# Masking the scores of a chunked recurrence on GpSimd, from a copy that ScalarE makes

## The chip, the cores and the metric

The kernel runs on one core of one Trainium2 chip. A core has five engines that run their own instruction streams and meet through semaphores: TensorE (PE; its weight loads are listed apart as PEld), VectorE (DVE), ScalarE (ACT), GpSimd (POOL) and SyncE (SP), which here only starts DMAs. TensorE runs at one of two granted clocks, 1.2 or 2.4 GHz; the profile gives the granted share as PEclk, 0.50 or 1.00. The metric is device time in microseconds. The kernel before took 2558.38 us, the median of 3 runs (2556.68 to 2562.55).

## The reference

Two transformer blocks on 2 sequences of 1024 tokens and 512 features, each block an attention-like part and a feed-forward part with a layer norm behind each. The change lies in the attention part of the second block, a linear layer trained while the sequence is read (chunks of 16 tokens, 16 heads of 32 features). For each chunk, with the state `S` of a head:

```
kh = ki @ S                                   # what the state says of the keys
kh_hat, rstd = norm of kh over its features
g  = w*kh_hat + b - (vi - ki);  gw = g*w
v_new = (gw - mean(gw) - kh_hat*mean(gw*kh_hat)) * rstd
A  = tril(qi @ ki.T) * eta
o  = qi + ln(qi @ S - A @ v_new)
S  = S - (ki*eta).T @ v_new
```

A chunk needs the state that the chunk before left. 64 chunks follow one another, and the two sequences and 16 heads are worked on side by side.

## The kernel before, in words

`build` runs seven stages one after the other, with a barrier of all engines between them: a gated recurrence, projections with a mixture of low-rank experts, `ttt_recurrence`, the output of the attention, shared experts, routed experts, a last norm. Only `ttt_recurrence` is touched.

In it the 16 heads stand in 4 groups of 4, and the groups in two halves, h = 0 and 1, of two groups each. 128 partitions hold 2 sequences x 4 heads x 16 tokens (or, for the contraction over features, 4 heads x 32 features). STEPS is 64. A half-step (n, h) is step n of half h; while one half waits on its chain, the other half is worked on. Each engine has its instructions written out in one fixed order, and each instruction waits on a semaphore counter of what it needs.

TensorE, per half-step (n, h), in this order: `keys_corrected(n+1, h)` (L1522) adds the masked key scores times the update `u` to the keys' products; `state_updated(n, h)` (L1532) adds the update to the state's accumulator and waits for `ub`; `queries_corrected(n, h)` (L1540) does the same for the query output; `keys_times_state` (L1492) and `queries_times_state` (L1501) start the next products of the other half; `prepare(n+1, h)` (L1512; L1515 in the last step, which has half the columns) multiplies the keys with the next keys and queries: these are the scores, 128 x 256 for a half, left in the accumulator bank `bA[h]`.

VectorE carries the long elementwise chain from the keys' products to `u` (L1375 to L1431) for the two halves in turn. Among these instructions stands the masking: `masked` (L1435) reads the 256 columns of `bA[h]`, multiplies them with a mask (ones for the key scores, the causal mask for the query scores) and writes `scores` to SBUF. It stands between the product `p` (L1415) and its sum `r2` (L1419).

ScalarE, per half-step: the square of the keys' products (L1325), a square root (L1327), the copy of the state to SBUF (L1334), the copy of the query output (L1341). GpSimd has one instruction per half-step: `by_sequence` (L1308) spreads `u` over the two sequences into `ub`, which `state_updated` needs:

```
def by_sequence(n, h):
    pool.wait_ge(done["u"][h], n + 1)
    nc.gpsimd.tensor_tensor(ub[n % 2][:, heads(h)], ...)
for n in range(STEPS):
    for h in range(HALVES):
        if n + 1 < STEPS:
            by_sequence(n, h)
```

`scores` and the accumulators `bA` have one buffer per half, `u` and `ub` have two by the parity of the step. Ahead of the first step PE multiplies matrices of zeros that nothing reads (`unread`, L1546). SP loads keys, queries and goals by tiles of 8 chunks into two buffers, and stores the query output behind each tile.

Of the kernel before, what the change touches and what calls it, by code (L numbers as in the profile page):

```python
# [6 lines left out]
ALU = mybir.AluOpType  # L7
# [6 lines left out]
P = 128  # L14
# [1138 lines left out]
def ttt_recurrence(nc, K, bank, a):  # L1153
# [5 lines left out]
    STEPS, FIRST = ST * NI, 4  # L1159
    ph = Phase(nc, "ttt")  # L1160
    HALVES, G = 2, KC
    GH = G // HALVES
    bS, bQ, bH, bA = bank[0:2], bank[2:4], bank[4:6], bank[6:8]
    R64 = HG * TTT
    mask, seq = ph.sb("mask", [P, 2 * R64]), ph.sb("seq", [P, 2])
    w_row, w2 = ph.sb("w_row", [P, G, DH]), ph.sb("w2", [P, G, DH])
# [3 lines left out]
    te = ph.sb2("te", [P, ST, G, DH + 1])  # L1170
    qh = ph.sb2("qh", [P, ST, G, DH])
    S = ph.sb("S", [P, G, B, DH])
    scores = ph.sb("scores", [P, G, 2 * R64])
    u, ub = ph.sb2("u", [P, G, DH]), ph.sb2("ub", [P, G, B, DH])
    sq, xw, v1, t, hat, gw, p, q, v2 = (ph.sb(f"{k}", [P, G, DH]) for k in ("sq", "xw", "v1", "t", "hat", "gw", "p", "q", "v2"))
    eps = ph.sb("eps", [P, 1])
    s2, sd, rs, r1, r2, re = (ph.sb(k, [P, HALVES, GH]) for k in ("s2", "sd", "rs", "r1", "r2", "re"))
    s = {n: nc.alloc_semaphore(name=f"ttt_{n}") for n in ("consts", "first", "keys0", "goals0", "zero", "still", "eps", "w2", "s0")}
    done = {n: [nc.alloc_semaphore(name=f"ttt_{n}{h}") for h in range(HALVES)] for n in (
        "S", "KH", "KS", "QS", "AK", "sq", "s2", "sd", "xw", "r1", "v1", "rs", "re",  # L1180
        "t", "hat", "gw", "p", "r2", "q", "v2", "u", "ub", "scores", "SU", "AU", "qh")}
    cleared, in_KQ, in_kk, in_te, qh_out = ([nc.alloc_semaphore(name=f"ttt_{n}{f}") for f in range(2)] for n in ("cleared", "in_KQ", "in_kk", "in_te", "qh_out"))

    def place(n):
        return n // ST % 2, n % ST
# [13 lines left out]
    def heads(h):  # L1199
        return slice(h * GH, (h + 1) * GH)  # L1200
# [11 lines left out]
    def goals_of_head(i, b, j):  # L1212
        src = rows("te", i)[b * P:(b + 1) * P, :].rearrange("(n t) (j e) -> j t n e", t=TTT, j=HG)
        return te[i % 2][of_head(b, j)].rearrange("t n g e -> t n (g e)"), src[j]

    def steps_of(i, k, b, steps):
        name, width = ("ks", "qs")[k], G * R64
        src = rows(name, i)[b * P:(b + 1) * P, steps.start * width:steps.stop * width].rearrange("p (n w) -> p n w", w=width)
        return KQ[i % 2][:, b, steps.start + k:steps.stop + k, k].rearrange("p n g t -> p n (g t)"), src
# [4 lines left out]
    def steps_landed(n):  # L1224
        f, turn = n // ST % 2, n // (2 * ST)
        return in_KQ[f], 16 * (6 * turn + (6 if n // ST + 1 < NI else 4))
# [5 lines left out]
    def keys_of_head(i, b, j):  # L1232
        keys_src = a["kk"][(i * B + b) * R64:(i * B + b + 1) * R64, :].rearrange("(j t) (n d) -> j t n d", j=HG, d=DH)
        return kk[i % 2][of_head(b, j), :, :, j].rearrange("t n g d -> t (n g) d"), keys_src[j]

    with nc.Block() as block:
# [57 lines left out]
        @block.gpsimd  # L1294
        def _(pool):
            for j in range(HG):
                pool.dma_start(*goals_of_head(0, 1, j)).then_inc(s["goals0"], 16)
            pool.wait_ge(cleared[0], 1)
            for b in range(B):
                for j in range(HG):  # L1300
                    pool.dma_start(*keys_of_head(0, b, j)).then_inc(s["keys0"], 16)
            nc.gpsimd.memset(kk[1][:], 0.0).then_inc(cleared[1], 1)

            pool.wait_ge(s["consts"], 16 * 3)

            def by_sequence(n, h):
                pool.wait_ge(done["u"][h], n + 1)
                nc.gpsimd.tensor_tensor(ub[n % 2][:, heads(h)], u[n % 2][:, heads(h)].unsqueeze(2).to_broadcast([P, GH, B, DH]),  # L1308
                                        seq[:].unsqueeze(1).unsqueeze(3).to_broadcast([P, GH, B, DH]), ALU.mult).then_inc(done["ub"][h], 1)

            for n in range(STEPS):
                for h in range(HALVES):
                    if n + 1 < STEPS:
                        by_sequence(n, h)

        @block.scalar
        def _(act):
            for k in range(2):
                for b in range(B):
                    act.dma_start(*steps_of(0, k, b, slice(0, FIRST + 1 - k))).then_inc(s["first"], 16)  # L1320
            nc.scalar.preload_act_table_set("sqrt_and_others")

            def deviation(n, h):
                act.wait_ge(done["KH"][h], n + 1)
                nc.scalar.activation(sq[:, heads(h)].rearrange("p g e -> p (g e)"), bH[h][:, 0:GH * DH], ACT.Square).then_inc(done["sq"][h], 1)  # L1325
                act.wait_ge(done["s2"][h], n + 1)
                nc.scalar.activation(sd[:, h], s2[:, h], ACT.Sqrt, scale=1.0 / DH, bias=eps[:, 0:1]).then_inc(done["sd"][h], 1)  # L1327

            def state(n, h):
                if n:  # L1330
                    act.wait_ge(done["SU"][h], n)
                else:
                    act.wait_ge(s["s0"], HALVES)
                nc.scalar.copy(S[:, heads(h)].rearrange("p g b e -> p (g b e)"), bS[h][:, 0:GH * B * DH]).then_inc(done["S"][h], 1)  # L1334

            def result(n, h):
                f, r = place(n)
                act.wait_ge(done["AU"][h], n + 1)
                if r == 0 and n >= 2 * ST:
                    act.wait_ge(qh_out[f], 16 * 8 * (n // (2 * ST)))  # L1340
                nc.scalar.copy(qh[f][:, r, heads(h)].rearrange("p g e -> p (g e)"), bQ[h][:, 0:GH * DH]).then_inc(done["qh"][h], 1)  # L1341

            for h in range(HALVES):
                state(0, h)
            act.wait_ge(s["eps"], 1)
            for h in range(HALVES):
                deviation(0, h)
            for n in range(STEPS):
                for h in range(HALVES):
                    if n + 1 < STEPS:  # L1350
                        deviation(n + 1, h)
                        state(n + 1, h)
                    result(n, h)

        @block.vector
        def _(dve):
# [73 lines left out]
                dve.wait_ge(done["v2"][h], n + 1)  # L1430
                nc.vector.tensor_tensor(u[n % 2][:, heads(h)], v2[:, heads(h)], over_e(re[:, h]), ALU.mult).then_inc(done["u"][h], 1)  # L1431

            def masked(n, h):
                dve.wait_ge(done["AK"][h], n + 1)
                nc.vector.tensor_tensor(scores[:, heads(h)], bA[h][:, 0:GH * 2 * R64].rearrange("p (g n) -> p g n", g=GH),  # L1435
                                        mask[:].unsqueeze(1).to_broadcast([P, GH, 2 * R64]), ALU.mult).then_inc(done["scores"][h], 1)

            def first_of(n, h):
                squares_summed(n, h)
                weighted(n, h)  # L1440
# [6 lines left out]
            def both(n, h, m, k):  # L1447
                to_goal(n, h)
                rates(n, h)
                along_keys(n, h)  # L1450
                masked(n, h)
                along_summed(n, h)
                if m < STEPS:
                    squares_summed(m, k)
                projected(n, h)
                if m < STEPS:
                    weighted(m, k)
                taken_off(n, h)
                if m < STEPS:
                    weighted_summed(m, k)  # L1460
                update(n, h)
                if m < STEPS:
                    weighted_centred(m, k)
                    inverse(m, k)
                    keys_normed(m, k)
                    weighted_normed(m, k)
# [7 lines left out]
        def _(pe):  # L1474
# [3 lines left out]
            def of(h):  # L1478
                return range(h * GH, (h + 1) * GH)
# [25 lines left out]
            def prepare(n, h):  # L1505
                if n == FIRST:
                    pe.wait_ge(*steps_landed(n))
                for g in of(h):
                    for b in range(B):
                        out = bA[h][half(b), column(g, 2 * R64)]  # L1510
                        if n + 1 < STEPS:
                            last = pe.matmul(out.rearrange("p (k n) -> p k n", k=2), keys(n, g, b), next_keys_and_queries(n, g, b),  # L1512
                                             start=True, stop=True, skip_group_check=True)
                        else:
                            last = pe.matmul(out[:, R64:], keys(n, g, b), queries(n, g, b), start=True, stop=True, skip_group_check=True)  # L1515
                last.then_inc(done["AK"][h], 1)
# [1124 lines left out]
```

## Time and profile before

| | |
|---|---|
| median of 3 runs | 2558.38 us |
| the profiled execution's own time | 2564.78 us |
| its span, first to last instruction | 2563.0 us |
| granted TensorE clock over the span | 0.925 |
| PE busy | 2202.2 us, 86% |
| DVE busy | 1570.0 us, 61% |
| ACT busy | 1117.1 us, 44% |
| POOL busy | 915.8 us, 36% |

The profiled execution is one execution, 6.40 us longer than the median. The page lists busy time over the whole span, in which each of the seven stages has limits of its own. Instructions of the recurrence run from about 801 to 1114 us. In a timeline row stand the start, the duration, the engine, the line, the operation, output and inputs, the shape, the count of merged instructions, and in brackets the idle time of the engine just ahead with what ended it. Matmuls are pipelined and their ends are modelled, so that the start of one group overlaps the end of the one before.

### The profile page before, as it was taken

What the parts mean: (1) busy time and instruction counts of PE and PEld (TensorE: products, weight loads), DVE (VectorE), ACT (ScalarE), POOL (GpSimd) and SP (SyncE); (2) the same over time, 40 slices, a digit from 0 to 9 for tenths busy, and PEclk for the clock granted to TensorE, in tenths of its full rate; (3) what the DMA queues carried; (4) which work ended last, traced back from release to release, by engine and by line L of the source; (5) the groups of instructions that cost most, each with busy time, mean ns of one, the idle gap of its engine ahead of it and who ended that gap; (6) DMA issues with size and microseconds to landing.
All of it is one profiled execution on the core that took longest, in us unless ns stands there. A gap on an engine that the chain in (4) does not pass through costs nothing. (4 is left out here: it accounts for less than half of the span.)

```text
span 2563.0 us, 58212 instructions
## 1 busy us (share of the span) xinstructions
PE 2202.2 (86%) x22743; PEld 1873.7 (73%) x22743; DVE 1570.0 (61%) x4450; ACT 1117.1 (44%) x2296; POOL 915.8 (36%) x802
## 2 busy tenths in 40 slices
PE   7999992899987999946689958999999999999920
PEld 6777772777766888834467748999998899999920
DVE  4445543565544999979666425565655565665658
ACT  4334432466661333324411105555555555555523
POOL 0000000122222111135202766566666566666621
PEclk9999995899987999979999978999999999999965
DMA  2110113355458476534300013423345423424157
GB/s 110 40 40 27 40 32 124 112 198 202 181 201 184 113 176 182 111 117 164 130 33 1 1 29 111 139 74 137 106 156 199 175 79 135 137 76 135 39 192 277
DMA packets 180907, 302.21 MB, mean 118 GB/s; under 512 B 63289, under 2 KB 123449, under 8 KB 170077
## 3 DMA queue, kind: packets, MB, share of 16 engines
q1 hardware_dynamic: 131869, 180.39, 21.8%
q0 software_dynamic: 44864, 116.20, 13.6%
q10 hardware_dynamic: 3984, 2.98, 0.5%
q8 instruction: 132, 2.16, 0.4%
q14 instruction: 58, 0.48, 0.1%
HBM read 298.56 MB, written 106.27 MB: 158 GB/s over the span
## 5 line engine op out<-in xcount | busy, mean ns | idle before, releaser
L91 PE MATMUL bank<-routed_xh,routed_guh 128*128 128x256 f32 (+1 forms) x1536 | 439.1, 286 | 29.7 <-DVE routed_xl L2346 29.6
L92 PE MATMUL bank<-routed_xh,routed_gul 128*128 128x256 f32 (+1 forms) x1536 | 438.6, 286 | 0.0
L93 PE MATMUL bank<-routed_xl,routed_guh 128*128 128x256 f32 (+1 forms) x1536 | 436.3, 284 | 0.0
L2380 DVE TENSOR_TENSOR routed_gul<-routed_guf,routed_guh 128x2816 fp32r<-128x2816 f32 x64 | 197.9, 3093 | 252.4 <-ACT routed_guh L2323 252.4
L91 PEld LDWEIGHTS bank<-routed_xh,routed_guh 128*128 128x128 f32 (+1 forms) x1536 | 281.9, 184 | 37.7 <-issue 35.2
L2264 POOL DMA_INDIRECT routed_x<-mid_x,routed_xi x132 | 279.1, 2114 | 56.3 <-issue 53.8
L93 PEld LDWEIGHTS bank<-routed_xl,routed_guh 128*128 128x128 f32 (+1 forms) x1536 | 283.5, 185 | 0.0
L92 PEld LDWEIGHTS bank<-routed_xh,routed_gul 128*128 128x128 f32 (+1 forms) x1536 | 281.8, 183 | 2.1
L2273 POOL DMA_INDIRECT mid_y<-routed_y,routed_yi x132 | 138.2, 1047 | 246.1 <-ACT routed_y L2339 223.6
L2333 ACT CAST routed_ih<-routed_sil 128x256 fp32r<-128x256 f32 (+1 forms) x192 | 77.9, 406 | 238.9 <-DVE routed_sil L2385 238.9
L2323 ACT CAST routed_guh<-routed_guf 128x2816 fp32r<-128x2816 f32 x64 | 163.4, 2554 | 36.6 <-DMA routed_guf<-in_GU,routed_wi 29.8
L2062 POOL DMA_INDIRECT mid_slots<-moe_pair,moe_slot x96 | 99.5, 1036 | 174.0 <-DVE moe_slot L1989 145.1
L91 PE MATMUL bank<-routed_dnh,routed_ih 128*128 128x512 f32 (+1 forms) x384 | 157.0, 409 | 0.0
L92 PE MATMUL bank<-routed_dnh,routed_il 128*128 128x512 f32 (+1 forms) x384 | 151.0, 393 | 0.0
L93 PE MATMUL bank<-routed_dnl,routed_ih 128*128 128x512 f32 (+1 forms) x384 | 150.4, 392 | 0.0
L1308 POOL TENSOR_TENSOR ttt_ub<-ttt_u,ttt_seq 128x128 f32<-128x128 f32 x126 | 50.2, 399 | 272.1 <-DVE ttt_u L1431 272.1
L325 POOL TENSOR_TENSOR gla_xt<-gla_xt,gla_shift 128x512 f32<-128x512 f32 x16 | 20.2, 1264 | 340.2 <-DMA gla_xt<-in_x 318.7
L2391 DVE TENSOR_TENSOR routed_il<-routed_sil,routed_ih 128x256 fp32r<-128x256 f32 (+1 forms) x192 | 83.1, 433 | 60.4 <-ACT routed_ih L2333 60.4
L2388 DVE TENSOR_TENSOR routed_dnl<-routed_dnf,routed_dnh 128x1536 fp32r<-128x1536 f32 x64 | 112.2, 1753 | 4.3 <-ACT routed_dnh L2331 4.3
L2339 ACT COPY routed_y<-bank 128x512 f32<-128x512 f32 x128 | 74.2, 588 | 86.8 <-PE bank L93 86.8
L2346 DVE TENSOR_TENSOR routed_xl<-bank,routed_xh 128x512 fp32r<-128x512 f32 x130 | 83.8, 686 | 34.8 <-ACT routed_xh L2310 34.8
L2268 POOL DMA_INDIRECT routed_guf<-in_GU,routed_wi x66 | 88.0, 1334 | 20.1 <-issue 20.1
(465 smaller groups left out, 5853.0 us busy)
## 6 DMA issues: line engine op xcount, KB each, us to landing
last_y<-mid_y SPq DMA_DIRECT2D x16, 1536.0 KB, 9.7
mid_ks<-ffn_kT SPq DMA_DIRECT2D x16, 1024.0 KB
mid_qs<-ffn_qT SPq DMA_DIRECT2D x16, 1024.0 KB
ttt_KQ<-mid_ks SPq DMA_DIRECT2D x14, 1024.0 KB, 9.4
ttt_KQ<-mid_qs SPq DMA_DIRECT2D x14, 1024.0 KB, 10.9
mid_te<-ffn_te SPq DMA_DIRECT2D x16, 264.0 KB, 4.1
gla_xT<-in_xT SPq DMA_DIRECT2D x16, 256.0 KB, 3.3
gla_xt<-in_x SPq DMA_DIRECT2D x16, 256.0 KB, 2.9
```

What stands on the lines that cost most here:

```text
L91: pe.matmul(out, hi(c), whi(c), start=start and c == 0, stop=False, skip_group_check=True)
L92: pe.matmul(out, lo(c), whi(c), start=False, stop=False, skip_group_check=True)
L93: last = pe.matmul(out, hi(c), wlo(c), start=False, stop=stop and c == n - 1, skip_group_check=True)
L2062: nc.gpsimd.indirect_dma_start(a["slots"], bass.IndirectOffsetOnAxis(ap=slot6[:, n, j:j + 1], axis=0), pair[:, n, j], None).then_inc(given ...
L2264: nc.gpsimd.indirect_dma_start(x[q][:, h], None, a["x3"], bass.IndirectOffsetOnAxis(ap=xi[q][:, h:h + 1], axis=0)).then_inc(x_in[q], 16)
L2268: nc.gpsimd.indirect_dma_start(dst[q][:], None, a[src], bass.IndirectOffsetOnAxis(ap=wi[q][:], axis=0), bounds_check=NR - 1, oob_is_err=Fa ...
L2273: nc.gpsimd.indirect_dma_start(a["y"], bass.IndirectOffsetOnAxis(ap=yi[q][:, h:h + 1], axis=0), y[q][:, h], None, bounds_check=B * L * TOP ...
L2323: nc.scalar.copy(guh[q][:].rearrange("p a c n -> p (a c n)"), guf[q][:]).then_inc(s["guh"].sem, 1)
L2346: last = nc.vector.tensor_tensor(xl[q][:, c].rearrange("p c t -> p (c t)"), t_bank[k][:], xh[q][:, c].bitcast(F32).rearrange("p c t -> p ( ...
L2380: nc.vector.tensor_tensor(gul[q][:].rearrange("p a c n -> p (a c n)"), guf[q][:], guh[q][:].bitcast(F32).rearrange("p a c n -> p (a c n)") ...
L2388: nc.vector.tensor_tensor(dnl[r][:].rearrange("p c n -> p (c n)"), dnf[r][:], dnh[r][:].bitcast(F32).rearrange("p c n -> p (c n)"), ALU.su ...
L2391: nc.vector.tensor_tensor(il[r][0:m, c], sil[k][0:m], ih[r][0:m, c].bitcast(F32), ALU.subtract).then_inc(s["il"].sem, 1)
```

## The change

`masked` leaves VectorE. ScalarE copies the raw scores from the accumulator to a new SBUF tile `raw` (`unmasked`), and GpSimd multiplies `raw` with the mask into `scores`. On ScalarE the copy is the last instruction of a half-step, behind the copy of the query output. On GpSimd `masked(n+1, h)` stands behind `by_sequence(n, h)` and ahead of the next half-step's `by_sequence`. It waits for the copy, and for the last readers of `scores` (`KH`, `AU`). `prepare` now waits until the scores of the step before have been copied.

```
-    scores = ph.sb("scores", [P, G, 2 * R64])
+    scores, raw = ph.sb("scores", [P, G, 2 * R64]), ph.sb("raw", [P, G, 2 * R64])
...
GpSimd
+            def masked(n, h):
+                pool.wait_ge(done["raw"][h], n + 1)
+                if n:
+                    pool.wait_ge(done["KH"][h], n + 1)
+                    pool.wait_ge(done["AU"][h], n)
+                nc.gpsimd.tensor_tensor(scores[:, heads(h)], raw[:, heads(h)], mask[:].unsqueeze(1).to_broadcast([P, GH, 2 * R64]),
+                                        ALU.mult).then_inc(done["scores"][h], 1)
+
+            pool.wait_ge(s["w2"], 1)
+            for h in range(HALVES):
+                masked(0, h)
             for n in range(STEPS):
                 for h in range(HALVES):
                     if n + 1 < STEPS:
                         by_sequence(n, h)
+                        masked(n + 1, h)
...
ScalarE
+            def unmasked(n, h):
+                act.wait_ge(done["AK"][h], n + 1)
+                if n:
+                    act.wait_ge(done["scores"][h], n)
+                nc.scalar.copy(raw[:, heads(h)].rearrange("p g n -> p (g n)"), bA[h][:, 0:GH * 2 * R64]).then_inc(done["raw"][h], 1)
...
+            for h in range(HALVES):
+                unmasked(0, h)
             for n in range(STEPS):
                 for h in range(HALVES):
                     if n + 1 < STEPS:
                         deviation(n + 1, h)
                         state(n + 1, h)
                     result(n, h)
+                    if n + 1 < STEPS:
+                        unmasked(n + 1, h)
...
VectorE
-            def masked(n, h):
-                dve.wait_ge(done["AK"][h], n + 1)
-                nc.vector.tensor_tensor(scores[:, heads(h)], bA[h][:, 0:GH * 2 * R64].rearrange("p (g n) -> p g n", g=GH),
-                                        mask[:].unsqueeze(1).to_broadcast([P, GH, 2 * R64]), ALU.mult).then_inc(done["scores"][h], 1)
...
                 along_keys(n, h)
-                masked(n, h)
                 along_summed(n, h)
...
TensorE
             def prepare(n, h):
                 if n == FIRST:
                     pe.wait_ge(*steps_landed(n))
+                if n:
+                    pe.wait_ge(done["raw"][h], n)
```

## Rows read from the trace of the kernel before

**Rows 1.** The --windows view: busy us (and instructions) by engine, PEclk, DMA share, GB/s.
```profile
832.00:1088.00 256.00, 255.01 (x4752) 218.59 (x4752) 247.64 (x1618) 84.96 (x432) 42.99 (x108) 1.00 0.60 146
801.60:806.60 5.00, 5.00 (x53) 4.62 (x52) 3.14 (x21) 1.04 (x4) 0.17 (x1) 0.50 1.13 285
1106.00:1110.30 4.30, 4.21 (x82) 3.56 (x79) 4.16 (x28) 1.47 (x8) 0.80 (x2) 1.00 0.01 4
1110.40:1111.80 1.40, 1.40 (x26) 1.28 (x24) 1.36 (x11) 0.56 (x3) 0.00 (x0) 0.50 0.00 0
1152.00:1248.00 96.00, 63.41 (x276) 41.89 (x276) 93.39 (x179) 47.73 (x101) 47.90 (x36) 1.00 0.47 156
```

**Rows 2.** Instructions of tile ttt_u: durations in ns, min/median/max, first and last start.
```profile
L1522 PE MATMUL bank<-ttt_u,ttt_scores x1008: 219/219/240, 812.2 to 1109.1; 64*64 64x32 f32 x168
L1308 POOL TENSOR_TENSOR ttt_ub<-ttt_u,ttt_seq x126: 393/399/401, 806.4 to 1109.0; 128x128 f32<-128x128 f32 x126
```

**Rows 3.** The timeline of one half-step, four engines, 952.0 to 954.7 us.
```profile
952.17 0.40 POOL L1308 TENSOR_TENSOR ttt_ub<-ttt_u,ttt_seq 128x128 f32<-128x128 f32 x1 [1.97 <-DVE ttt_u L1431]
...
952.62 0.66 PE L1532 MATMUL bank<-ttt_ub,ttt_kk 128*128 128x64 f32 x4
...
953.13 0.42 DVE L1435 TENSOR_TENSOR ttt_scores<-bank,ttt_mask 128x256 f32<-128x256 f32 x1
...
953.21 0.42 PE L1540 MATMUL bank<-ttt_u,ttt_scores 64*64 64x32 f32 x8
953.46 0.21 DVE L1419 TENSOR_REDUCE ttt_r<-ttt_p 128x2 f32<-128x64 f32 x1
...
953.56 0.42 PE L1492 MATMUL bank<-ttt_S,ttt_KQ 128*64 128x32 f32 x8
...
953.82 0.41 PE L1501 MATMUL bank<-ttt_S,ttt_KQ 128*64 128x32 f32 x8
...
954.05 0.64 PE L1512 MATMUL bank<-ttt_KQ 128*64 128x128 f32 x8
...
954.18 0.21 ACT L1341 COPY ttt_qh<-bank 128x64 f32<-128x64 f32 x1
954.24 0.22 DVE L1431 TENSOR_TENSOR ttt_u<-ttt_v,ttt_re 128x64 f32<-128x64 f32 x1
...
954.54 0.40 POOL L1308 TENSOR_TENSOR ttt_ub<-ttt_u,ttt_seq 128x128 f32<-128x128 f32 x1 [1.97 <-DVE ttt_u L1431]
954.62 0.20 PEld L1522 LDWEIGHTS bank<-ttt_u,ttt_scores 64*64 64x64 f32 x4 [0.17 <-DVE ttt_u L1431]
```

**Rows 4.** Groups of ACT by line and form: busy us, mean ns, idle before.
```profile
L2339 ACT COPY routed_y<-bank 128x512 f32<-128x512 f32 x128 | 74.2, 588 | 86.8 <-PE bank L93 86.8
L1334 ACT COPY ttt_S<-bank 128x128 f32<-128x128 f32 x128 | 31.4, 246 | 0.0
```

**Rows 5.** Groups of POOL by line and form: busy us, mean ns, idle before.
```profile
L1662 POOL TENSOR_TENSOR out_qg<-out_qg,out_sg 128x512 f32<-128x512 f32 x16 | 23.5, 1472 | 1.3
L833 POOL TENSOR_TENSOR ffn_te<-ffn_te,ffn_tm 128x512 f32<-128x512 f32 x16 | 16.8, 1049 | 55.7 <-DVE ffn_tm L1036 55.7
```

**Rows 6.** The timeline of the recurrence's first and last matmuls, PEclk 0.50 (and an ACT row).
```profile
804.80 1.12 PE L1512 MATMUL bank<-ttt_KQ 128*64 128x128 f32 x8
...
1110.36 0.64 PE L1501 MATMUL bank<-ttt_S,ttt_KQ 128*64 128x32 f32 x8
1110.81 0.67 PE L1515 MATMUL bank<-ttt_KQ 128*64 128x64 f32 x8
1111.42 0.64 PE L1540 MATMUL bank<-ttt_u,ttt_scores 64*64 64x32 f32 x8
1111.99 0.64 PE L1501 MATMUL bank<-ttt_S,ttt_KQ 128*64 128x32 f32 x8
...
1112.11 0.21 ACT L1341 COPY ttt_qh<-bank 128x64 f32<-128x64 f32 x1 [0.91 <-PE bank L1540]
```

More of the change, by code:

```diff
@@ L1180, in ttt_recurrence @@
         "S", "KH", "KS", "QS", "AK", "sq", "s2", "sd", "xw", "r1", "v1", "rs", "re",
-        "t", "hat", "gw", "p", "r2", "q", "v2", "u", "ub", "scores", "SU", "AU", "qh")}
+        "t", "hat", "gw", "p", "r2", "q", "v2", "u", "ub", "raw", "scores", "SU", "AU", "qh")}
     cleared, in_KQ, in_kk, in_te, qh_out = ([nc.alloc_semaphore(name=f"ttt_{n}{f}") for f in range(2)] for n in ("cleared", "in_KQ", "in_kk", "in_te", "qh_out"))
```

## The prediction

> **What bounds the kernel now.** I read the busy time by stretch first, then one half-step of the recurrence in order of time, then who waits for whom in it. In the middle of the recurrence, 832 to 1088 us, PE is busy 255.0 of 256 us at the full clock (1.00, 2.4 GHz) and DVE 247.6; ACT and POOL have 85.0 and 43.0 [rows 1]. So two engines are nearly full together. A half-step takes 2.37 us: the first and the last start of L1522 are 812.2 and 1109.1 us, the last 0.15 us into its group, with 126 groups of 8, hence (1109.1 - 0.15 - 812.2)/125 [rows 2]; the two starts of L1308, 952.17 and 954.54, give the same [rows 3]. In the timeline PE has only 0.17 us of idle, waiting for DVE's `u`: L1522's load starts at 954.62, `u` ended at 954.46, and the last matmul of `prepare` is over at 954.05 + 0.64 = 954.69 [rows 3]. The reader is to see two things there. DVE gives L1435 a slot of 0.33 us (953.13 to 953.46), and that is what the change frees. And `prepare`, whose scores are to be copied and masked, comes last in PE's half-step, 0.23 us *behind* the end of the next half's `u`.
>
> **What the change removes.** 0.33 us of DVE per half-step. If nothing else moved, PE's 0.17 us of idle would be all that could be won, since PE is full beyond it: 0.17 x 126 = 21 us.
>
> **What it adds to the path.** POOL works in order. `masked(n+1, h)` now stands behind `by_sequence(n, h)` and ahead of the next half's `by_sequence`. It waits for ACT's copy, the copy for `prepare(n+1, h)`, and `prepare` comes on PE behind `state_updated(n, h)`, which waits for the `by_sequence` just done. Behind the waiting mask is queued the next `by_sequence`, and for its `ub` waits PE's `state_updated`, with the rest of PE's half-step behind it in PE's order. That closes a loop: ub, PE from L1532 to the end of `prepare`, copy, mask, next ub. Before, ub started 0.08 us after `u`, whatever `prepare` did [rows 3]. Now a half-step cannot be shorter than the loop. Its terms:
>
> - PE, starts of L1532, L1540, L1492, L1501, L1512 and its end: 0.59 + 0.35 + 0.26 + 0.23 + 0.64 = 2.07 us at 2.4 GHz [rows 3].
> - PE's end to ACT: 1112.06 to 1112.11, 0.05 [rows 6].
> - The copy of 128x256 from the bank. ACT copies 128x128 in 0.246 and 128x512 in 0.588 [rows 4]; a line between them gives 0.246 + 0.342/3 = 0.36. These two rows are also its bounds. ACT is free by then: its last work, L1341, ends at 954.39, ahead of 954.69 [rows 3].
> - ACT to POOL: no such row; DVE to POOL is 954.46 to 954.54, 0.08 [rows 3].
> - The mask on POOL, 128x256 and two inputs. 128x128 takes 0.399 [rows 2], 128x512 1.049 to 1.472 [rows 5]; lines from the first to the latter two give 0.62 and 0.76. I take 0.66, nearer to the lower, for the row of 128x128 was itself taken in this stage beside a full DVE. Bounds 0.40 and 1.47.
> - ub 0.40, to PE 0.05 (952.57 to 952.62) [rows 3].
>
> The Trainium skill, "GPSIMD Engine Reference", section 3.1, gives 4497 ns for a two-input GpSimd operation of 2048 elements per partition, an estimate of 0.56 us for 256; the rows of 128x512 (1.05 to 1.47 for an estimate of 1.12) bear that scale out. By it the sum below would be 0.10 x 126 = 13 us less.
>
> At 2.4 GHz the loop is 2.07 + 0.05 + 0.36 + 0.08 + 0.66 + 0.40 + 0.05 = 3.67 us, against 2.37: 1.30 more, 1.30 x 126 = 164 us.
>
> **The clock.** With a loop of 3.67 us PE stands idle for about a third of it: its own work is the former 2.37. Whether the granted clock stays at 2.4 GHz under that pattern no row shows directly, and two rows come near. Against it: at the recurrence's end, up to 1110.3 us, PE was busy 4.21 of 4.30 us with these same small matmuls, only that `prepare` had half its columns (L1515) and one L1492 was missing, and the clock went from 1.00 to 0.50 at 1110.4 [rows 1]. A half-step slightly thinner than usual was followed by the low clock; the changed half-step is a third thinner. And at the beginning, 801.6 to 806.6 us, these matmuls ran back to back at 0.50 without the clock rising [rows 1]. For it: from 1152 to 1248 us PE is busy 63.4 of 96 us, the same two thirds, at 1.00, though with wide matmuls [rows 1]. I go by the rows of the same matmuls: the clock falls to 1.2 GHz early in the recurrence and stays there.
>
> Price at 1.2 GHz [rows 6]: L1540 to the next group 0.57 (1111.42 to 1111.99), L1501 to `prepare` 0.45 (1110.36 to 1110.81), `prepare` 1.12 (804.80). For L1532 and L1492 no clean row: double their pitch, 1.18 and 0.52. Sum 3.84 us in place of 2.07. Bounds: all five at the smallest ratio seen, 0.57/0.35 = 1.6, give 3.3; all doubled 4.1. The rest of the loop isn't PE's and keeps 1.60. Loop 5.44 us, 3.07 more than before, x 126 = 387 us.
>
> **What hides, and what doesn't count.** Of DVE's gain nothing is left on the path: `u` is ready long before POOL gets to it, for its chain needs L1522, which PE issues early, while it waits for ub. ACT's other instructions (square, root, state copy) wait for things that precede `prepare`. `prepare`'s new wait is for a copy one step old: free. The two masks of step 0 and their copies lie beside PE's 22 unread matmuls. POOL's DMA issues and its memset come earlier. No DMA is moved; loads and stores get more time per half-step. At the end one copy and one mask come ahead of the last L1540, about 1 us, left out.
>
> **Sum.** 2564.8 (the profiled execution) + 387 = 2952; it is 6.4 us above the median of the runs, so I forecast 2945 for the median. The likeliest case's own range comes from the PE term (3.3 to 4.1), copy 0.33 to 0.40 and mask 0.60 to 0.76: loops of 4.8 to 5.9 us, 2865 to 3005. At the far bounds (copy 0.25 and mask 0.40 with PE 3.3; 0.59, 1.47 and 4.1) it would be 4.5 and 6.7 us, 2830 and 3105.
>
> **Rivals.**
> *The loop, but the clock stays.* 2564.8 + 164 - 6.4 = 2722; with copy and mask at their low bounds (0.25 and 0.40) the loop is 3.30 and the time 2675. For it speaks the stage at 1152 us, against it the fall at 1110.4 us.
> *The loop, with the clock going up and down.* Half of the half-steps at either level: (2945 + 2722)/2 = 2834. At 801.6 to 806.6 us nothing rose in 5 us of the denser pattern, which speaks against it. The Trainium skill, "TensorE: Matmul & The Clock Gate", section "A second HAM failure mode: psum-queue depth-cycling", says that brief idle times of PE between groups of matmuls, often enough, make the clock go back and forth between its two levels. By that rule the time would be this one; the fall at 1110.4 us agrees with its first half, and no row here shows a return under such a pattern.
> *Faster: the mask is in time.* One mechanism at one place, POOL's wait for the copy: if `prepare` ended early enough, POOL would sit in no wait, DVE would lose 0.33 us per half-step and PE its 0.17 us of idle: 2558.4 - 21 = 2537. POOL itself has room, 0.40 + 0.66 = 1.06 of 2.37 us. The point from which it decides: `prepare` has to end 0.05 + 0.36 + 0.08 + 0.66 - 0.08 = 1.07 us before `u` does. It ends 0.23 us after [rows 3], and even with copy and mask at no cost the loop has 2.07 + 0.05 + 0.08 + 0.40 + 0.05 = 2.65 us, more than 2.37. So only an order on the engines other than the written one would bring it about.
>
> **How the numbers follow.** Low clock throughout 0.72; full clock 0.16; mixed 0.07; in time 0.03; remainder (something in between, within the bound) 0.02. The range from 2680 to 3010 takes in the second and third cases and most of the first, and leaves out the ends: about 0.87 of the weight minus the first case's tails, some 0.85. The measurement can tell 0.2%, 5 us, from no change: faster 0.03, same 0.02, slower 0.95.
>
> **What will show it.** In the changed kernel's timeline: a POOL multiplication of 0.66 us between two ub, released by ACT's copy of 0.36, which is released by L1512's successor; L1532's idle time ended by POOL; L1522 no longer waiting for DVE; a half-step of 5.4 us (3.7 if the clock stays); PEclk 0.50 from shortly after 813 us. DVE busy 42 us less in sum. Wrong would be: ub starting right after `u`; a half-step under 2.65 us; the clock back at 1.00 for long stretches.

## The result and the profile after

The changed kernel takes 2915.73 us (median of 8 runs, 2904.91 to 2918.70), the kernel before 2558.45 us (median of 8): 1.1393 times as long, 95% interval 1.1372 to 1.1414. That is 357 us slower. The forecast was 2945 us, with a range of 2680 to 3010.

First the changed kernel's view by stretch, the recurrence's beginning and its main part (busy us by PE, PEld, DVE, ACT and POOL, then PEclk, DMA share, GB/s):

```profile
807.00:812.00 5.00, 4.17 (x72) 3.42 (x68) 3.72 (x25) 2.11 (x9) 1.08 (x2) 1.00 1.14 296
812.00:814.60 2.60, 1.32 (x33) 1.04 (x29) 1.71 (x9) 1.00 (x4) 1.08 (x2) 1.00 0.58 60
814.60:1454.00 639.40, 508.90 (x5386) 430.09 (x5386) 284.20 (x1718) 167.65 (x612) 131.65 (x244) 0.50 0.24 59
```

Where [rows 1] showed PE at 255 of 256 us and DVE at 248, no engine is full any more: PE has 80% of its stretch, DVE 44%. That is what a loop through several engines looks like in a table of busy times. And the granted clock is 1.00 up to 814.6 us and 0.50 from there to the end.

Who waits for whom in the recurrence (total us, times, longest):

```profile
POOL ttt_scores L1316 <- ACT ttt_raw L1359: 504.5, 122, 4.2
...
ACT ttt_raw L1359 <- PE bank L1530: 205.4, 122, 1.7
...
PE bank L1550 <- POOL ttt_ub L1308: 130.7, 122, 1.3
```

Read in a circle: GpSimd's mask waits for ScalarE's copy, the copy for PE's scores (L1530 is `prepare`, formerly L1512), and PE's state update (L1550, formerly L1532) for GpSimd's ub. GpSimd no longer waits for VectorE's `u`.

One half-step of it in the timeline, to be held against [rows 3]:

```profile
1001.02 0.37 ACT L1359 COPY ttt_raw<-bank 128x256 f32<-128x256 f32 x1 [1.69 <-PE bank L1530]
1001.47 0.72 POOL L1316 TENSOR_TENSOR ttt_scores<-ttt_raw,ttt_mask 128x256 f32<-128x256 f32 x1 [4.14 <-ACT ttt_raw L1359]
...
1002.15 0.40 POOL L1308 TENSOR_TENSOR ttt_ub<-ttt_u,ttt_seq 128x128 f32<-128x128 f32 x1
...
1002.60 1.12 PE L1550 MATMUL bank<-ttt_ub,ttt_kk 128*128 128x64 f32 x4 [1.06 <-POOL ttt_ub L1308]
...
1003.65 0.64 PE L1558 MATMUL bank<-ttt_u,ttt_scores 64*64 64x32 f32 x8
...
1004.22 0.64 PE L1508 MATMUL bank<-ttt_S,ttt_KQ 128*64 128x32 f32 x8
...
1004.66 0.62 PE L1517 MATMUL bank<-ttt_S,ttt_KQ 128*64 128x32 f32 x8
...
1005.09 1.10 PE L1530 MATMUL bank<-ttt_KQ 128*64 128x128 f32 x8
...
1006.24 0.37 ACT L1359 COPY ttt_raw<-bank 128x256 f32<-128x256 f32 x1 [1.69 <-PE bank L1530]
```

The reader is to follow the chain down the rows: copy, mask, ub, PE's five groups, next copy. From copy to copy it takes 1006.24 - 1001.02 = 5.22 us, against 2.37 before. ub starts straight behind the mask, without idle time in brackets: `u` has long been there. 2.85 us for each of the 126 half-steps make 359 us, and 357 were measured.

### The profile page after: what moved, and what is told of

It is laid out like the page before. It is cut to its first block and busy times, and to the rows that moved or that the text cites. A ratio compares the mean times of both kernels' runs of the same rounds, so it can differ in the third digit from the quotient of the medians.

```text
span 2900.5 us, 58594 instructions
## 1 busy us (share of the span) xinstructions
PE 2410.2 (83%) x22743; PEld 2046.1 (71%) x22743; DVE 1572.3 (54%) x4322; ACT 1189.8 (41%) x2424; POOL 999.6 (34%) x930
## 5 line engine op out<-in xcount | busy, mean ns | idle before, releaser
L1316 POOL TENSOR_TENSOR ttt_scores<-ttt_raw,ttt_mask 128x256 f32<-128x256 f32 x128 | 92.4, 722 | 541.4 <-ACT ttt_raw L1359 541.4
L1550 PE MATMUL bank<-ttt_ub,ttt_kk 128*128 128x64 f32 x504 | 139.3, 432 | 133.7 <-POOL ttt_ub L1308 133.7
L1397 DVE TENSOR_REDUCE ttt_s<-ttt_sq 128x2 f32<-128x64 f32 x128 | 28.2, 221 | 369.1 <-ACT ttt_sq L1337 369.1
L1550 PEld LDWEIGHTS bank<-ttt_ub,ttt_kk 128*128 128x128 f32 x504 | 116.2, 320 | 150.1 <-POOL ttt_ub L1308 131.5
L1530 PE MATMUL bank<-ttt_KQ 128*64 128x128 f32 x1008 | 137.8, 427 | 0.0
L1359 ACT COPY ttt_raw<-bank 128x256 f32<-128x256 f32 x128 | 47.6, 372 | 210.0 <-PE bank L1530 207.9
```

Of the source, the lines that this page charges most:

```text
L1316: nc.gpsimd.tensor_tensor(scores[:, heads(h)], raw[:, heads(h)], mask[:].unsqueeze(1).to_broadcast([P, GH, 2 * R64]), ALU.mult).then_inc(d ...
L1550: last = pe.matmul(bS[h][:, column(g, B * DH)], kk[f][:, r, g].rearrange("p j d -> p (j d)"), ub[n % 2][:, g].rearrange("p b e -> p (b e)" ...
```

## The experiments

Theory 1 is that of the forecast: a loop through GpSimd's order, and on top of it the low clock that PE's idle time brings. Against it stand the added work itself (the copy, the multiplication beside VectorE, `prepare`'s new wait) and, on the other side, the loop or the clock alone. The line numbers shift a little from kernel to kernel; operation, tile and shape tell which instruction a row is.

**The mask one place later.**

```
                     if n + 1 < STEPS:
                         by_sequence(n, h)
-                        masked(n + 1, h)
+                        if n + h:
+                            masked(n + h, 1 - h)
+            masked(STEPS - 1, 1)
```

> The changed kernel with one difference: on GpSimd each mask stands one place later, behind the next half's ub. Theory 1 (a loop through GpSimd's order, and the low clock that follows from PE's idle time): the loop is open, ub starts 0.08 us after u again, the half-step goes back to PE's own 2.2 to 2.37 us, PEclk 1.00, and the time is 2537 to 2560 us, at or a little under the kernel before. Theory 2 (the added work itself costs: ScalarE's copy of 0.37 us, GpSimd's 0.72 us beside VectorE, or the new wait of prepare): all of that is still there, so the time stays near 2916, over 2800 at the least.

Measured: six executions, two at 2587 and 2589 us and four from 2627 to 2650, median 2630; they scatter too much for an interval. Even by the longest, 266 us of the 357 are gone by moving one instruction past another: the loop, with what hangs on it, is shown as the main cause. But 2537 to 2560 was missed; 26 to 89 us over the kernel before (2560.7 us on the same chip) remain, and they have another cause. The profile, taken from the execution of 2589 us, has three parts:

```profile
832.00:960.00 128.00, 128.00 (x2406) 1.00 0.59 145
966.00:1088.00 122.00, 116.44 (x2066) 1.00 0.60 149
1094.00:1140.00 46.00, 46.00 (x508) 0.50 0.01 2
```

Up to 960 us PE is full (PE's busy us, PEclk) and a half-step takes 2.35 us. Then PE has gaps, at 2.60 us per half-step, and from 1094 us the clock is low, at 4.09. Against 2.37 us, some 49 half-steps of the second kind and 11 of the third, less the gain in the first, make about 29 us; this execution was 28 us over the kernel before. The four longer executions had a mean granted clock of 0.89 to 0.90 over the whole kernel, against 0.92 in the two short ones, which fits an earlier fall; only this one has a trace. The switch from the first part to the second stands in the timeline of this kernel, with a row of either side:

```profile
957.60 0.73 POOL L1316 TENSOR_TENSOR ttt_scores<-ttt_raw,ttt_mask 128x256 f32<-128x256 f32 x1 [0.53 <-ACT ttt_raw L1361]
...
958.01 0.41 DVE L1447 TENSOR_TENSOR ttt_q<-ttt_hat,ttt_r 128x64 f32<-128x64 f32 x1
...
962.29 0.72 POOL L1316 TENSOR_TENSOR ttt_scores<-ttt_raw,ttt_mask 128x256 f32<-128x256 f32 x1 [0.53 <-ACT ttt_raw L1361]
962.42 0.67 DVE L1439 TENSOR_TENSOR ttt_p<-ttt_gw,ttt_hat 128x64 f32<-128x64 f32 x1
...
1001.07 0.72 POOL L1316 TENSOR_TENSOR ttt_scores<-ttt_raw,ttt_mask 128x256 f32<-128x256 f32 x1
...
1001.21 0.67 DVE L1431 TENSOR_TENSOR ttt_gw<-ttt_t,ttt_te 128x64 f32<-128x64 f32 x1
```

Products of VectorE that take 0.22 us elsewhere take 0.41 and 0.67 here, and each ends 0.08 or 0.09 us behind the end of GpSimd's mask (958.42 and 958.33; 963.09 and 963.01; 1001.88 and 1001.79). Which product is hit depends on the phase between the two engines. While it is `q`, its 0.19 us cost PE nothing. Once it is `gw`, early in the chain, 0.44 us are lost there and the 0.19 of `q` are won back: 0.25 us net of a chain that has nothing to spare, and the half-step grew by just that, from 2.35 to 2.60. It also stays so: from then on the mask starts straight behind ub (1001.07 has no idle time in brackets), hence at a fixed time after `u`, and `gw`, which follows `u` on VectorE, meets it in every half-step. That VectorE is held up by GpSimd's reads was a new theory, tested below.

**The copy alone.** GpSimd has only ub; VectorE masks at its old place, but from `raw`.

```
-                        masked(n + 1, h)          # GpSimd
...
+            def masked(n, h):                     # VectorE
+                dve.wait_ge(done["raw"][h], n + 1)
+                nc.vector.tensor_tensor(scores[:, heads(h)], raw[:, heads(h)], ...)
```

> ScalarE's copy alone: GpSimd has only ub, and VectorE masks at its old place, but from raw in SBUF. Theory 1: the copy stands on no path, VectorE keeps its slot, PE stays full: 2550 to 2570 us, PEclk 1.00. Theory 2 with the copy as the cost: 0.37 us x 126 = 47 us over the kernel before, about 2605; with prepare's wait for the copy as the cost, about the same or more.

Measured: 2559.38 us, ratio 0.9999 (0.9977 to 1.0021). In this kernel the copy and `prepare`'s wait for it cost nothing that can be measured.

**PE filled while it waits.**

```
                         keys_corrected(n + 1, h)
+                        unread(bS[h], D - GH * B * DH, 6)
                         state_updated(n, h)
```

> The changed kernel, with 6 unread matmuls of 384 columns on PE behind each keys_corrected, where PE idles 1.1 to 1.3 us waiting for ub. They compute nothing that is read. Theory 1: the loop stays, the clock does not: PEclk 1.00, half-step 3.67 to 3.75 us, (3.70 - 2.37) x 126 = 168 us over the kernel before, about 2726 (2710 to 2745). Rival (the loop alone makes the time, the clock has no price of its own): near 2916. If the clock stays at 0.50 in spite of them, the 6 take some 1.9 us and delay L1550: about 3030.

Measured: 2729.9 us, ratio 1.067 (1.0625 to 1.0714), 169 us over the 2560.7 us of the kernel before on the same chip; 2726 had been worked out. PE's busy us and clock, and the half-step:

```profile
832.00:1230.00 398.00, 391.63 (x5352) 1.00 0.38 93
```
```profile
952.92 1.33 PE L1564 MATMUL bank<-ttt_still 128*128 128x384 f32 x6
954.29 0.66 PE L1550 MATMUL bank<-ttt_ub,ttt_kk 128*128 128x64 f32 x4
...
956.63 1.34 PE L1564 MATMUL bank<-ttt_still 128*128 128x384 f32 x6
```

From L1564 to L1564 it is 3.71 us at clock 1.00. This kernel does more work than the changed one and is 186 us faster. So the 357 us fall into two parts: 169 us are the loop at the full clock, 186 us the clock, and the remaining 2 are within the scatter. What it is in the added matmuls that keeps the clock up, the run does not tell.

**The mask twice.** Each mask is multiplied first into a spare tile, then into `scores`.

> The changed kernel with every mask multiplied twice on GpSimd, first into a spare tile. Theory 1: each microsecond of GpSimd between prepare and the next ub is on the loop: (0.72 + 0.05) x 126 = 97 us over the changed kernel, about 3013, half-step 5.99 us. Rival (GpSimd's work is hidden beside a slow PE and the clock alone makes the time): 2916, no change.

Measured: 3012.55 us, ratio 1.1783 (1.1736 to 1.183): 97 us over the changed kernel, as worked out. The two masks start 0.80 us apart, with ub straight behind them:

```profile
1004.83 0.72 POOL L1317 TENSOR_TENSOR ttt_spare<-ttt_raw,ttt_mask 128x256 f32<-128x256 f32 x1 [4.20 <-ACT ttt_raw L1363]
1005.63 0.72 POOL L1320 TENSOR_TENSOR ttt_scores<-ttt_raw,ttt_mask 128x256 f32<-128x256 f32 x1
1006.32 0.40 POOL L1309 TENSOR_TENSOR ttt_ub<-ttt_u,ttt_seq 128x128 f32<-128x128 f32 x1
```

GpSimd's 0.72 us stand on the path with their full length, even while PE runs at half its clock.

**A product on GpSimd that nobody needs, in the kernel before.**

```
                 nc.gpsimd.tensor_tensor(ub[n % 2][:, heads(h)], ...).then_inc(done["ub"][h], 1)
+                if n:
+                    pool.wait_ge(done["spare"][h], n)
+                nc.gpsimd.tensor_tensor(spare[:, h]..., mask..., mask..., ALU.mult).then_inc(done["spare"][h], 1)
```

> The kernel before, with one multiplication of 128x256 on GpSimd behind each ub, mask times mask into a spare tile that nothing reads. Nothing waits for it but the next ub, which has 1.97 us to spare. Theory A (a GpSimd operation that reads SBUF holds up VectorE's operations with two inputs from SBUF, as the 0.40 to 0.67 us of single products beside the late mask suggest): one or two of VectorE's products are stretched by 0.2 to 0.45 us in each half-step, on a chain with nothing to spare, so 25 to 57 us over the kernel before at the full clock, 2585 to 2620, and more if the clock falls. Theory B (nothing held up; the late mask costs by ScalarE's copy ahead of the square): no change, 2550 to 2570.

Measured: 2755.09 us, ratio 1.0762 (1.073 to 1.0794). Two stretches, and two rows at the full clock:

```profile
828.00:868.00 40.00, 37.33 (x666) 30.48 (x664) 38.83 (x228) 11.85 (x61) 14.89 (x30) 1.00 0.23 49
880.00:1280.00 400.00, 400.00 (x4312) 343.46 (x4311) 270.39 (x1469) 97.41 (x392) 97.24 (x196) 0.50 0.33 79
```
```profile
826.35 0.63 POOL L1314 TENSOR_TENSOR ttt_spare<-ttt_mask 128x256 f32<-128x256 f32 x1
...
826.54 0.52 DVE L1412 TENSOR_TENSOR ttt_gw<-ttt_t,ttt_te 128x64 f32<-128x64 f32 x1
```

`gw`, both of whose inputs lie in SBUF, takes 0.52 us, ending 0.08 us behind the product. The half-step is 2.67 us then (ub at 823.32 and 825.99), 0.30 more than before, inside the 0.2 to 0.45 named. That alone would be 38 us; the rest of the 192 us came with the clock, which went to 0.50 in 868 to 876 us. From then on a half-step takes 4.09 us.

**A memset in its place.** The same with `nc.gpsimd.memset(spare[:, h], 0.0)` of 768 columns.

> The same with a memset of 128x768 in place of the multiplication: about as long on GpSimd (0.66 us, by 3.53 us for 4096 columns), but it reads nothing. Theory A: VectorE is not held up, 2550 to 2570. Rival (any GpSimd work beside VectorE holds it up): 2585 to 2620, as with the product.

Measured: 2562.5 us, ratio 1.0002 (0.9985 to 1.002). The memset takes 0.74 us, longer than the product, and `gw` runs in the middle of it:

```profile
950.63 0.74 POOL L1314 MEMSET ttt_spare<- 128x768 f32 x1
950.85 0.23 DVE L1412 TENSOR_TENSOR ttt_gw<-ttt_t,ttt_te 128x64 f32<-128x64 f32 x1
```

So neither GpSimd's being busy nor its writing to SBUF holds VectorE up. What the product has and the memset lacks is its reads of SBUF (and the multiplication itself, which these two runs do not part from them). The Trainium skill, "SBUF — State Buffer", section "Who interferes with whom", puts it on the reads: a VectorE instruction with two SBUF inputs contends with a GpSimd instruction that reads SBUF, not with one that only writes it. These two runs agree, 0.52 against 0.23 us.

**Only the query half masked, on GpSimd, at the later place.** ScalarE copies into `scores` itself; the key half's mask is all ones.

```
+                nc.gpsimd.tensor_tensor(scores[:, heads(h), R64:], scores[:, heads(h), R64:],
+                                        mask[:, R64:].unsqueeze(1).to_broadcast([P, GH, R64]), ALU.mult)...
```

> The late mask (behind the next half's ub), but only on the 128 query columns per half that need it: ScalarE copies all 256 into scores, GpSimd multiplies half of them in place. GpSimd's operation goes from 0.72 to about 0.40 us. If GpSimd's time beside VectorE is what the late mask still costs, half of that goes: 2545 to 2600, less spread, the clock kept. If ScalarE's copy ahead of the square is the cost, it stays near 2590 to 2650.

Measured: 2555.11 us, ratio 0.9982 (0.9966 to 0.9998). The instruction takes 0.455 us, `q` beside it 0.24 in place of the 0.41 of the first experiment, and the clock stays:

```profile
951.92 0.46 POOL L1313 TENSOR_TENSOR ttt_scores<-ttt_scores,ttt_mask 128x128 f32<-128x128 f32 x1 [0.80 <-ACT ttt_scores L1359]
...
952.21 0.24 DVE L1445 TENSOR_TENSOR ttt_q<-ttt_hat,ttt_r 128x64 f32<-128x64 f32 x1
```

This is the fastest version tried, by 0.2%, at the edge of what can be told.

**Only the query half masked, on VectorE.** The same copy, and VectorE multiplies half of it in place at the old place.

> No GpSimd: ScalarE copies all 256 columns into scores, VectorE multiplies in place only the 128 that need it, at the old place. VectorE's slot goes from 0.33 to about 0.20 us, PE has 0.17 us of idle to give: at best 0.13 x 126 = 16 us under the kernel before, 2542 (2538 to 2560), PEclk 1.00. If something else than VectorE sets the half-step there, no change.

Measured: 2560.99 us, ratio 0.9988 (0.9973 to 1.0002): no change, although VectorE has time to spare now. The weight loads tell why, here and in the version just above. Here are `u`, the end of `prepare` (L1524) and the load and matmuls that need `u`:

```profile
950.20 0.21 DVE L1441 TENSOR_TENSOR ttt_u<-ttt_v,ttt_re 128x64 f32<-128x64 f32 x1
...
950.46 0.64 PE L1524 MATMUL bank<-ttt_KQ 128*64 128x128 f32 x8
...
951.03 0.31 PEld L1534 LDWEIGHTS bank<-ttt_u,ttt_scores 64*64 64x64 f32 x8 [0.17 <-issue]
951.03 0.42 PE L1534 MATMUL bank<-ttt_u,ttt_scores 64*64 64x32 f32 x8
```

`u` is ready at 950.41, 0.62 us ahead of the load that needs it, and still the load has 0.17 us of idle ahead of it, now put down to "issue". In [rows 3] the same 0.17 us was put down to VectorE's `u`. It is the weight load's own: it is there with `u` early or late, and it is 0.33 us at the low clock. And it is no idle time of the matmuls, whose row has none in brackets.

## Why the prediction was right, and where it missed

*The loop.* Right in its parts and its place. The waits after are the circle that was named, and its last turn at 2.4 GHz, before the clock fell, fits too:

```profile
810.34 0.40 POOL L1308 TENSOR_TENSOR ttt_ub<-ttt_u,ttt_seq 128x128 f32<-128x128 f32 x1
...
810.88 0.63 PE L1550 MATMUL bank<-ttt_ub,ttt_kk 128*128 128x64 f32 x4 [0.82 <-POOL ttt_ub L1308]
...
814.10 0.40 POOL L1308 TENSOR_TENSOR ttt_ub<-ttt_u,ttt_seq 128x128 f32<-128x128 f32 x1
...
814.55 1.01 PE L1550 MATMUL bank<-ttt_ub,ttt_kk 128*128 128x64 f32 x4 [1.28 <-POOL ttt_ub L1308]
```

From ub to ub it is 3.76 us, from L1550 to L1550 3.67, and 3.71 in the run with PE filled; 3.67 had been worked out.

*The clock.* It fell at 814.6 us, after two slow half-steps, and stayed low for the 639 us to the end, as forecast. The run with PE filled gives its price, 186 us, by itself; the forecast's sums had 164 us for the loop and 223 for the clock, and 169 and 186 were measured. Choosing the low clock was a judgement between two rows that spoke for either (0.72 against 0.16), and the reason given, that a slightly thinner half-step was enough, was borne out later: the unneeded product (2.67 us) was followed by the fall within some 60 us, the late mask (2.60 us) only after 130. The rival with a full clock (2722) describes that run (2729.9), not the change. The rival in which the clock goes up and down did not come about: there is one fall and no return. The Trainium skill, "TensorE: Matmul & The Clock Gate", section "A second HAM failure mode: psum-queue depth-cycling", tells of such a back and forth; the rows of this recurrence show the fall and no return.

*The sizes.* 2945 was 29 us too much, and it is the term of PE at 1.2 GHz that was too large:

| term, us | forecast | measured |
|---|---|---|
| L1550 (doubled for want of a row) | 1.18 | 1.05 |
| L1558 | 0.57 | 0.57 |
| L1508 (doubled) | 0.52 | 0.44 |
| L1517 | 0.45 | 0.43 |
| L1530 | 1.12 | 1.10 |
| copy | 0.36 | 0.37 |
| mask, to the start of ub | 0.66 | 0.68 |
| ub and three hand-overs | 0.58 | 0.58 |
| loop | 5.44 | 5.22 |

The two doubled terms were 0.21 us too long together, 26 us over 126 half-steps. The terms with a row at 1.2 GHz are right within 0.02 us. The mask itself takes 0.722 us, between the two lines drawn, but the next instruction on GpSimd starts 0.04 us before it ends. The estimate of 0.56 us from the figure of the Trainium skill ("GPSIMD Engine Reference", section 3.1) was further off than the 0.66 from the rows of this kernel; 0.72 was measured.

*The step that failed.* "PE's 0.17 us of idle would be all that could be won" rested on the releaser printed beside it, and on taking idle time of the weight loads for idle time of PE. [rows 1] spoke against it: PE busy 255.01 of 256 us leaves 0.01 us in each of 108 half-steps, not 0.17. The two versions that unload VectorE show what there was to win: the half-step went from 2.37 to 2.35 us, 3 to 4 us in all, not 21. So the rival on the faster side was priced some six times too high, and its point was not enough either: with the mask in time (the first experiment) the kernel is still slower than before. What it lacked is the hold-up between GpSimd's reads and VectorE, which the forecast did not have at all. In the changed kernel itself that hold-up is there (`q` and the next product take 0.29 and 0.30 us), but off the path, as VectorE idles.

*A sign that did not come.* VectorE's busy time was to fall by 42 us in sum. Over the recurrence it went from 294.9 us (800 to 1115 us) to 293.2 (800 to 1457). Some 0.15 us per half-step, 19 us, are the two held products just named, against 0.22 us each in the kernel before; the rest was not taken apart. Busy time is no measure of what an engine was relieved of when the rhythm changes with it.

## What to carry to other kernels

An instruction moved to an engine with room brings its wait with it into that engine's order: ask what is queued behind it, and whether what it waits for comes later than what the queue needs next. A loop that leaves TensorE idle can cost as much through the clock as through the wait: here 186 us against 169. And an idle time whose releaser ended just before it isn't shown to be that engine's; make the releaser early and see whether the idle time goes.

## What the runs showed of the hardware

- In this recurrence a half-step that went from 2.37 to 2.67 us (the unneeded product) was followed by the fall to 0.50, and one of 2.60 us (the late mask) kept 1.00 for 130 us and then fell too. In both, PE was then busy 400 of 400 and 46 of 46 us with the same matmuls, and the clock did not come back before the end of the recurrence.
- VectorE's products with two SBUF inputs that began while a GpSimd product of 128x256 ran ended 0.08 or 0.09 us behind it: 0.52 and 0.67 us in place of 0.22. Two instructions of which neither waits for the other can so meet in every half-step and settle in a slower rhythm, as `gw` and the mask did in the first experiment.
- What made the clock fall in that experiment at its particular time, and in four of six executions presumably earlier, was not tried and stays open.
